# Attention with gates repeated by DMA: a slot of its own for every hand-over between engines, separate PSUM banks for the next pair's projections, and the rotation summed in PSUM

**Profiler page.** One profiled execution on the slowest core, in us unless ns is written; L12 is line 12 of the kernel. 1 busy time (PEld: TensorE's weight loads), 2 busy tenths in 40 slices (PEclk: granted clock), 3 DMA queues, 4 the chain that ended last, 5 costly groups with the idle time before them and its releaser, 6 DMA issues.

```text
span 724.9 us, 17997 instructions; the slowest of 8 cores (721.3 to 724.9 us)
## 1 busy us (share of the span) xinstructions
PE 587.1 (81%) x3809; PEld 461.8 (64%) x3809; DVE 650.8 (90%) x5456; ACT 534.1 (74%) x2260; POOL 315.9 (44%) x590
## 2 busy tenths in 40 slices
PE   4466667899976799997679998788998988989986
PEld 2343345666654566674456666567888878878876
DVE  2899999999999999999999999678888888889766
ACT  2788888888887888888788888347676676776852
POOL 1454453766754356774435775342412404216001
PEclk9999999999999999999999999979999999999999
DMA  4122212000000000000000000305345434543500
GB/s 106 34 72 72 60 35 70 2 2 2 2 1 2 2 2 2 1 2 3 2 2 1 2 3 2 97 11 96 74 91 102 99 73 93 120 80 74 101 17 15
DMA packets 18059, 29.56 MB, mean 41 GB/s; under 512 B 1824, under 2 KB 5792, under 8 KB 17952
## 3 DMA queue, kind: packets, MB, share of 16 engines
q1 hardware_dynamic: 17952, 28.41, 18.1%
HBM read 27.88 MB, written 0.52 MB: 39 GB/s over the span
## 4 chain that ended last, share of the span: by engine, by line
DVE 60%; PE 18%; ACT 9%; issue 8%; POOL 3%; DMA 1%; POOLq 0%; DVEq 0%; ACTq 0%
DVE terms L1064 9%; DVE terms L1031 8%; DVE bank L1041 8%; DVE k_scores L1056 7%; DVE terms L1044 5%; DVE terms L1051 5%; DVE coeffs L1069 4%; DVE u_sb L1207 2%; PE bank L1678 2%; PE bank L1659 2%; ACT uT_hi L902 2%; DVE smax L1225 2%; PE bank L1339 2%; PE bank L1452 2%; PE bank L1503 2%
## 5 line engine op out<-in xcount | busy, mean ns | idle before, releaser
L1432 PE MATMUL bank<-base_scores,raw 32*32 32x31 f32 (+15 forms) x896 | 131.1, 230 | 86.0 <-DVE raw L1051 70.5
L756 ACT ACTIVATE bank<-k_scores,shift 32x32 f32<-32x32 f32 x448 | 141.0, 315 | 53.5 <-DVE k_scores L1056 39.2
L1432 PEld LDWEIGHTS bank<-base_scores,raw 32*32 32x32 f32 x896 | 79.0, 135 | 158.9 <-DVE raw L1051 142.4
L765 ACT ACTIVATE k_scores<-bank,coeffs 32x31 f32<-32x31 f32 (+1 forms) x448 | 122.0, 272 | 15.4 <-PE bank L1432 5.6
L1064 DVE CUSTOM_DVE_ANT_0 terms<-k_scores,bank 32x32 f32<-32x32 f32 x446 | 113.5, 254 | 1.5 <-ACT k_scores L765 0.4
L1056 DVE SCALAR_TENSOR_TENSOR k_scores<-bank,score,shift 32x1 f32<-32x1 f32 x447 | 91.0, 204 | 0.0
L1031 DVE CUSTOM_DVE_ANT_0 terms<-k_scores,bank 32x32 f32<-32x32 f32 x447 | 88.8, 199 | 0.0
L493 POOL TENSOR_TENSOR vm<-vm 128x256 f32<-128x256 f32 (+1 forms) x32 | 23.4, 730 | 139.7 <-DVE vm L1167 138.5
L1044 DVE CUSTOM_DVE_ANT_0 terms<-k_scores,bank 32x32 f32<-32x32 f32 x447 | 80.0, 179 | 0.0
L1051 DVE CUSTOM_DVE_ANT_0 terms<-coeffs,bank 32x32 f32<-32x32 f32 x448 | 76.2, 170 | 0.0
L1041 DVE RECIPROCAL bank<-bank 32x1 f32<-32x1 f32 x448 | 73.1, 163 | 2.0 <-ACT bank L756 1.5
(11 more groups left out here) (261 smaller groups left out, 1722.9 us busy)
## 6 DMA issues: line engine op xcount, KB each, us to landing
gate_ring<-gates_dram SPq DMA_DIRECT2D x28, 512.0 KB, 7.5
wraw<-in_wsplit SPq DMA_DIRECT2D x21, 256.0 KB, 2.9
wo<-in_wo SPq DMA_DIRECT2D x16, 256.0 KB, 8.4
gate_ring<-gates_dram SPq DMA_DIRECT2D x4, 384.0 KB, 8.6
gate_ring<-gates_dram SPq DMA_DIRECT2D x4, 128.0 KB, 6.2
rows<-in_rows SPq DMA_DIRECT2D x1, 320.0 KB, 5.1
xs<-in_x SPq DMA_DIRECT2D x1, 256.0 KB, 3.2
w<-in_w SPq DMA_DIRECT2D x1, 256.0 KB, 5.4
```

Source lines behind the costliest of these rows:

```text
L756: nc.scalar.activation(by_slot(e_row[n % 2]), row(m, u), ACT.Exp, bias=shift[:, n % 2:n % 2 + 1], scale=-1.0, accum_out=z_row[n % 2]).then ...
L765: nc.scalar.activation(key_block(m)[:, u, after(u):], column_bank[:, 0:ROWS - after(u)], ACT.Identity, scale=coeffs[:, m % 2, 1, c:c + 1]) ...
L1432: nc.tensor.matmul(column_bank[:, 0:ROWS - after(u)], raw[:, n % 4, 0:1].to_broadcast([KEYS, KEYS]), base_scores[:, m % 2, after(u):ROWS], ...
```

**Old kernel.**

- time, median of 3: 726.2 us
- the profiled execution's own time: 726.68 us
- its span (slowest core; all cores 721.3 to 724.9): 724.9 us
- busy of the span: TensorE, VectorE, ScalarE, GpSimd: 587.1 us (81%), 650.8 (90%), 534.1 (74%), 315.9 (44%)
- slots of the attention: from about 475 us to: about 706 us
- TensorE clock granted between 490 and 690 us: 1.00
- VectorE's rotation of one part (L1142 to L1146), mean ns of each: 413, 279, 279, 424, 791
- VectorE per unit: maximum, gates, low part, reciprocal, mean ns: 689, 680, 761, 154

**Task.**

```
q = _rope(jnp.einsum('bsd,hdp->bhsp', x, Wq))          # rotates the first 32 of 64 dimensions
k = _rope(jnp.einsum('bsd,hdp->bhsp', x, Wk))
gv = _gate(x, Wsel_v)
v = jnp.einsum('bsd,bhse,hedp->bhsp', x, gv, Wv)
att = jax.nn.softmax(jnp.einsum('bhsp,bhtp->bhst', q, k) / np.sqrt(P), axis=-1)
o = jnp.einsum('bhst,bhtp->bhsp', att, v)
go = _gate(x, Wsel_o)
return jnp.einsum('bhsp,bhse,hepd->bsd', o, go, Wo)
```

**Patch.** In the slots, the maximum and the exponential of a unit move from its own slot to the next one (`SOFTMAX_AFTER`), the copy of the transposed weights to the one after the transposes (`MOVED_AFTER`), the turning of the output from slot 4 to 5, the low part to slot 6 and the projection from slot 5 to 7; the order of the steps within a slot changes on ScalarE and VectorE. `uT_hi` and `uT_lo` hold three pairs of units instead of two. The next pair's values use bank 4, its queries and keys bank 6, and the turned output bank 3 alone; the values come in slots 1 and 3 and the queries and keys in 2 and 4 (before: 2 and 4, 3 and 5). The copy `keys_again` comes one slot later. The rotation multiplies by the cosine in place in PSUM, keeps the sine products in `turned_by`, whose unrotated half is zero, and adds both over all 64 dimensions, instead of a copy and an add over 32. `values(1)` runs ahead of the first slot. The buffer for output weights has three slots instead of four, its loads are issued ahead of the gate loads, and `goT` lies in `x2n`. After the last unit there are 8 slots instead of 6.

```diff
...
-T_HEAD1, T_QK, T_HEAD0 = 0, (3, 5), 6
-T_VALUES = (2, 4)
-GATE_SLOTS, OUTPUT_WEIGHT_SLOTS = 2, 4
+T_HEAD1, T_QK, T_HEAD0 = 0, (2, 4), 6
+T_VALUES = (1, 3)
+VALUES_BANK, QK_BANK, TURNED_BANK = 4, 6, 3
+GATE_SLOTS, OUTPUT_WEIGHT_SLOTS = 2, 3
-WEIGHTS_AFTER, INVERTED_AFTER, OUTPUT_AFTER, TURNED_AFTER, PROJECTED_AFTER = 1, 2, 3, 4, 5
+WEIGHTS_AFTER, OUTPUT_AFTER, TURNED_AFTER, PROJECTED_AFTER = 1, 3, 5, 7
+SOFTMAX_AFTER, INVERTED_AFTER, MOVED_AFTER, GATED_AFTER, LOW_AFTER = 1, 2, 2, 5, 6
+PAIR_BUFFERS = 3
...
-rot2 = sb("rot2", [P, 2, 4, NROT])
+turned_by = sb("turned_by", [P, 2, 4, PD])
...
-uT_hi = sb("uT_hi", [P, 2, CH, 2, P], F32R)
-uT_lo = sb("uT_lo", [P, 2, CH, 2, P], F32R)
-goT = sb("goT", [P, S])
+uT_hi = sb("uT_hi", [P, PAIR_BUFFERS, CH, 2, P], F32R)
+uT_lo = sb("uT_lo", [P, PAIR_BUFFERS, CH, 2, P], F32R)
+goT = x2n[:].rearrange("p t d -> p (t d)")
...
 def head_bank(n, head):
-    return bank[3 if (n, head) == (0, 1) else 6]
+    return bank[TURNED_BANK if (n, head) == (0, 1) else QK_BANK if n == 0 or head else VALUES_BANK]
+def values_bank(h):
+    return bank[QK_BANK if h == 1 else VALUES_BANK]
...
+        if h + 1 < H:
+            sp.wait_ge(s["wo_split"], h + 1 - OUTPUT_WEIGHT_SLOTS + 1)
+            load_output_weights(h + 1)
-        if h + GATE_SLOTS < H:
-            sp.wait_ge(s["wo_split"], h + GATE_SLOTS - OUTPUT_WEIGHT_SLOTS + 1)
-            load_output_weights(h + GATE_SLOTS)
...
         for t in range(begin, end):
-            i = t - TURNED_AFTER
+            i = t - MOVED_AFTER
+            if i < UNITS and (not first or i >= 0):
+                act.wait_ge(s["p_transposed"], base + i + 1)
+                if not first or i >= 2:
+                    act.wait_ge(s["o_mm"], base + i - 1)
+                nc.scalar.copy(pT[:, i % 2, :], bank[2][:]).then_inc(s["pT_ready"], 1)
+            i = t - SOFTMAX_AFTER
+            if i < UNITS and (not first or i >= 0):
+                act.wait_ge(s["s_max"], base + i + 1)
+                if not first or i >= 2:
+                    act.wait_ge(s["p_transposed"], base + i - 1)
+                k = i % UNITS
+                nc.scalar.activation(probs[:, i % 2, :], bank[i % 2][:], ACT.Exp, bias=smax[:, k:k + 1],
+                                     accum_out=ssum[:, k:k + 1]).then_inc(s["s_exp"], 1)
+            i = t - GATED_AFTER
-                if i % 2 == 0 and (not first or i >= 4):
-                    act.wait_ge(s["y_mm"], base + i - 2)
-                nc.scalar.copy(uT_hi[:, i // 2 % 2, :, i % 2, :], u_sb[:, i % 2, :, :]).then_inc(s["uT_sb"], 1)
+                n = base + i
+                if n % 2 == 0 and n >= 2 * PAIR_BUFFERS:
+                    act.wait_ge(s["y_mm"], n - 2 * PAIR_BUFFERS + 2)
+                nc.scalar.copy(uT_hi[:, n // 2 % PAIR_BUFFERS, :, n % 2, :], u_sb[:, n % 2, :, :]).then_inc(s["uT_sb"], 1)
             i = t - OUTPUT_AFTER
+            if t == T_HEAD1 + 1 and not first:
+                keys_again(b * PAIRS + hp, 1)
-            i = t - WEIGHTS_AFTER
-            if i < UNITS and (not first or i >= 0):
-                act.wait_ge(s["p_transposed"], base + i + 1)
-                if not first or i >= 2:
-                    act.wait_ge(s["o_mm"], base + i - 1)
-                nc.scalar.copy(pT[:, i % 2, :], bank[2][:]).then_inc(s["pT_ready"], 1)
-            if t < UNITS:
-                act.wait_ge(s["s_max"], base + t + 1)
-                if not first or t >= 2:
-                    act.wait_ge(s["p_transposed"], base + t - 1)
-                nc.scalar.activation(probs[:, t % 2, :], bank[t % 2][:], ACT.Exp, bias=smax[:, t:t + 1],
-                                     accum_out=ssum[:, t:t + 1]).then_inc(s["s_exp"], 1)
-            if t == T_HEAD1 and not first:
-                keys_again(b * PAIRS + hp, 1)
-            if t == T_HEAD0 and not ending:
+            if t == T_HEAD0 + 1 and not ending:
...
-        slots(0, hp, 0, UNITS + (HEAD_SLOTS if ending else 0), hp == 0, {} if hp else {2: last_gates_moved}, ending=ending)
+        slots(0, hp, 0, UNITS + (HEAD_SLOTS if ending else 0), hp == 0, {} if hp else {3: last_gates_moved}, ending=ending)
...
     def rotate(b, hp, part):
-        x = bank[5 if (hp, part) == (0, 0) else 6][:].rearrange("p (t a r) -> p t a r", t=2, a=4)
+        x = bank[5 if (hp, part) == (0, 0) else QK_BANK][:].rearrange("p (t a r) -> p t a r", t=2, a=4)
...
         def table(t, a, z):
-        nc.vector.tensor_tensor(o[:, :, :, 0:NROT], x[:, :, :, 0:NROT], table(cos_t, 0, NROT), ALU.mult)
-        nc.vector.tensor_tensor(rot2[:, :, :, 0:hr], x[:, :, :, hr:NROT], table(sin_t, 0, hr), ALU.mult)
-        done(nc.vector.tensor_tensor(rot2[:, :, :, hr:], x[:, :, :, 0:hr], table(sin_t, hr, NROT), ALU.mult))
-        nc.vector.tensor_copy(o[:, :, :, NROT:], x[:, :, :, NROT:]).then_inc(s["qk_read"], 1)
-        nc.vector.tensor_tensor(o[:, :, :, 0:NROT], o[:, :, :, 0:NROT], rot2[:], ALU.add).then_inc(s["qk_ready"], 1)
+        nc.vector.tensor_tensor(turned_by[:, :, :, 0:hr], x[:, :, :, hr:NROT], table(sin_t, 0, hr), ALU.mult)
+        done(nc.vector.tensor_tensor(turned_by[:, :, :, hr:NROT], x[:, :, :, 0:hr], table(sin_t, hr, NROT), ALU.mult))
+        done(nc.vector.tensor_tensor(x[:, :, :, 0:NROT], x[:, :, :, 0:NROT], table(cos_t, 0, NROT), ALU.mult))
+        nc.vector.tensor_tensor(o, x, turned_by[:], ALU.add).then_inc(s["qk_ready"], 1)
+    done(nc.vector.memset(turned_by[:, :, :, NROT:], 0.0))
...
-        nc.vector.tensor_tensor(vm[:], bank[4 if h < 2 else 6][:].rearrange("p (e r) -> p e r", e=E), g, ALU.mult)\
+        nc.vector.tensor_tensor(vm[:], values_bank(h)[:].rearrange("p (e r) -> p e r", e=E), g, ALU.mult)\
...
         for t in range(begin, end):
-            i = t - TURNED_AFTER
+            i = t - SOFTMAX_AFTER
+            if i < UNITS and (not first or i >= 0):
+                k = i % UNITS
+                dve.wait_ge(s["s_mm"], base + i + 1)
+                nc.vector.tensor_reduce(smax[:, k:k + 1], bank[i % 2][:], AX, ALU.max, negate=True)\
+                  .then_inc(s["s_max"], 1)
+            i = t - INVERTED_AFTER
+            if i < UNITS and (not first or i >= 0):
+                dve.wait_ge(s["s_exp"], base + i + 1)
+                nc.vector.reciprocal(srec[:, i % UNITS:i % UNITS + 1], ssum[:, i % UNITS:i % UNITS + 1])\
+                    .then_inc(s["sum_inverted"], 1)
+            i = t - GATED_AFTER
...
-                turned = bank[3 + i % 2][:, 0:P].unsqueeze(1).to_broadcast([P, CH, P])
+                if not first or i >= 2:
+                    dve.wait_ge(s["uT_low"], base + i - 1)
+                turned = bank[TURNED_BANK][:, 0:P].unsqueeze(1).to_broadcast([P, CH, P])
+            i = t - LOW_AFTER
+            if i < UNITS and (not first or i >= 0):
+                n = base + i
+                dve.wait_ge(s["uT_sb"], n + 1)
+                nc.vector.tensor_tensor(uT_lo[:, n // 2 % PAIR_BUFFERS, :, n % 2, :], u_sb[:, n % 2, :, :],
+                                        uT_hi[:, n // 2 % PAIR_BUFFERS, :, n % 2, :].bitcast(F32), ALU.subtract)\
+                    .then_inc(s["uT_low"], 1)
-            i = t - INVERTED_AFTER
-            if i < UNITS and (not first or i >= 0):
-                dve.wait_ge(s["s_exp"], base + i + 1)
-                nc.vector.reciprocal(srec[:, i % UNITS:i % UNITS + 1], ssum[:, i % UNITS:i % UNITS + 1])\
-                    .then_inc(s["sum_inverted"], 1)
-            i = t - TURNED_AFTER
-            if i < UNITS and (not first or i >= 0):
-                dve.wait_ge(s["uT_sb"], base + i + 1)
-                pair, side_ = i // 2 % 2, i % 2
-                nc.vector.tensor_tensor(uT_lo[:, pair, :, side_, :], u_sb[:, i % 2, :, :],
-                                        uT_hi[:, pair, :, side_, :].bitcast(F32), ALU.subtract)\
-                    .then_inc(s["uT_low"], 1)
-            if t < UNITS:
-                dve.wait_ge(s["s_mm"], base + t + 1)
-                nc.vector.tensor_reduce(smax[:, t:t + 1], bank[t % 2][:], AX, ALU.max, negate=True)\
-                  .then_inc(s["s_max"], 1)
...
-            pe.wait_ge(s["qk_read" if h % 2 else "qk_low"], h)
+            pe.wait_ge(s["vm_ready"], h if h % 2 else h - 1)
+            if h % 2 == 0 and h > 2:
+                pe.wait_ge(s["qk_low"], h - 1)
-            pe.wait_ge(s["vm_ready"], h)
+            pe.wait_ge(s["qk_low"], h)
-            last = nc.tensor.matmul(bank[4 if h < 2 else 6][:], xhl[x][:, LAST_TOKENS], whl[w][:, WV + h * 512:WV + (h + 1) * 512],
+            last = nc.tensor.matmul(values_bank(h)[:], xhl[x][:, LAST_TOKENS], whl[w][:, WV + h * 512:WV + (h + 1) * 512],
     def queries_keys(b, hp, part):
-        pe.wait_ge(s["vm_ready"], 2 * (b * PAIRS + hp) + part + 1)
+        if part:
+            pe.wait_ge(s["qk_ready"], 2 * hp + 1)
+        else:
+            pe.wait_ge(s["qk_low"], 2 * hp)
+            if hp == 1:
+                pe.wait_ge(s["vm_ready"], 2)
```

(50 more changed lines are left out.)

**Effect.** Faster: a run takes 3.6% less time than it did.

The kernel after the change takes 699.97 us, the median of four runs (698.5 to 701.03), against 726.18 before: 26.2 us less, a ratio of 0.9639 with a 95% interval of 0.9617 to 0.9662. The forecast was 711 us with a range of 703 to 720: the right direction, and 11 us too little.

What follows compares the result with a forecast made beforehand. TensorE's own work was to bound the attention's slots, a pair falling from 28.7 to about 26.3 us. Seven pairs gain 16.8 us and the drain adds 1.5: 726.2 - 16.8 + 1.5 = 711 us, range 703 to 720.

Steps and rivals of the forecast that it cites:

- no engine was full before: Attention slots before the change: in 40 us TensorE was busy for 35.4 and VectorE for 34.0, at full clock.
- TensorE would become the bound: Attention slots after the change: TensorE's own work sets the pair, with VectorE and ScalarE close behind; about 26.3 us per pair.
- its own work, 25.3 us per pair, stays: Attention slots: TensorE's work of 25.3 us in each pair of heads is unchanged, out of 28.7 us per pair before.
- that crowding: Attention slots: 1 us per pair allowed because VectorE and ScalarE are nearly as full as TensorE, giving about 26.3 us.
- the rotation would save 0.6 us of VectorE per pair: Rotation of queries and keys: it goes from about 1.9 to 1.6 us, saving 0.6 us of VectorE per pair.
- The slow add: Old rotation on VectorE: a short copy and this add become one add of full width, about 1.9 to 1.6 us.
- the last pair gains nothing: Last pair of heads: nothing is prepared for a next one, and its 2.65 us slots are already TensorE's own work.
- the pipeline drains later by 1.5 us: End of the attention: the pipeline is two slots deeper, which adds about 1.5 us to the time.
- The way to the other side: Gate loads queue behind the output weights' split: 1.5 us late for each of 14 heads, about 732 us; slower given 0.07.

**Why the prediction was right in direction and too small in size.**

**The main cause.** The change makes TensorE the only bound of the attention's slots. Before, it was busy for 158.4 of the 176 us from 500 to 676 us; after, for 159.4 of 160, and the chain of waits in that stretch runs through TensorE alone. One pair of heads went from 28.67 to 25.07 us, and seven pairs give 25.2 of the 26.2 us. That TensorE sets this is shown by taking work from it: with one of the projection's three products left out, 2.05 us per pair, the kernel took 691.5 us instead of 700.0.

**Which part of the change does it.** Neither the slots nor the banks alone, but both together:

| | slots as before | slots as after |
|---|---|---|
| one bank for the next pair | 726.6 us, 28.7 per pair | 733.9 us, 29.9 to 31.3 per pair |
| two banks | 715.8 us, 26.8 per pair | 700.0 us, 25.1 per pair |

(All but the first with the new rotation, which alone, in the kernel before, measured 727.2 us; and all but the first turn the output in one bank and not in two in turn, which was not tried apart.) The second bank is worth 11 us with the old slots and 34 us with the new; the new slots cost 7 us with one bank and give 16 with two. In the kernel with one bank and the new slots TensorE's clock also fell to 0.50 for some microseconds of some pairs: at full clock a pair took 29.9 us, still 1.2 more than before, and 30.9 to 31.3 where it fell. So some of the 34 us, 3 to 4 by the spans of its cores, are clock and not waits.

A count on the program explains the table; no run isolates it. The next pair's work has six users of a bank (two values, two parts of queries and keys, two turned heads). If each needs one slot of TensorE to fill and the next slot of VectorE to empty, that is twelve slots, and a pair has eight. With two banks each has three users, six slots. With one bank TensorE waited in three slots of each pair for VectorE's last step of the same slot. VectorE taking that step earlier in the slot gave back 12 of the 34 us (721.6 us), and made the gate product late instead. The Trainium skill says, under "PSUM — Partial Sum Buffer", PSUM bank collisions raise a hardware error, that PSUM is to be guarded by bank and quarter of its partitions, or simply by bank, and not by address; this kernel does it by bank, so a hand-over frees a whole bank. No run here let two engines meet in a bank. The Trainium skill, "Perfetto Trace Analysis", Optimization Strategy, says that the same gap repeating on the engine that should be saturated "can mean there isn't enough SBUF/PSUM for the next tile to be allocated". The traces agree: in 160 us of the kernel with one bank and the new slots TensorE's matmuls waited 19.5 us for VectorE to read it (7.9, 7.4 and 4.2), and in the changed kernel, with two banks, they waited for no other engine in that stretch.

**Point by point.**

- That no engine was full before and that TensorE would become the bound: right. That its own work, 25.3 us per pair, stays: nearly. The 25.3 was read from 40 us, 1.4 pairs; over six pairs it was 158.4 / 176 x 28.67 = 25.8 us before, and 25.0 after. A part of its busy time was itself made by waits: over six pairs the first of the three products of queries and keys took 328 ns in the mean before and 281 after.
- "I allow 1 us per pair for that crowding", so 26.3 us per pair: this step failed. TensorE was idle for 0.1 us of a pair of 25.07. The pair was forecast 1.23 us too long, 0.9 by the allowance and 0.3 by the work, and over seven pairs these are 8.6 of the 11 us missed. VectorE was busy for 23.0 us of a pair (146.8 of 160 us) and ScalarE for 20.0 (127.3 of 160). The likely reason, argued and not tried apart: with 2 us of margin over the second engine, and a slot of reserve at each hand-over, every late step was caught up before TensorE needed it. The allowance is real where the margin is gone: with TensorE's work cut to 23.0 us against 22.5 of VectorE's, a pair cost 0.9 us more than its fullest engine. The size was right for another kernel than this one.
- That the rotation would save 0.6 us of VectorE per pair, and that this is part of the gain: not confirmed. Alone in the kernel before, the new rotation did take 1.68 us instead of 1.98 for each of two parts per pair, and the time stayed at 727.2 us. In the new slots the old rotation takes 1.60 us and the new one 1.67; with the old one put back there, VectorE was busy for 146.87 us instead of 146.80 of 160, and the kernel took 702.1 us (700.0 to 703.3), a range that overlaps that of the changed kernel (698.5 to 701.0). The old add took 791 ns in the mean before, where it began inside an operation of GpSimd, and 416 in the new slots, where it began ahead of one. The slow add that the forecast counted on removing was slow by its place and not by its arithmetic.
- That the last pair gains nothing: right, 2.62 us a slot against 2.65.
- That the pipeline drains later by 1.5 us: this term missed too. On the slowest cores it was 12.4 us before and 12.1 after, from the start of the last scores to the end of the last projection; the 1.8 us between this and the forecast are the second part of what was missed. Half of that is the clock: on the slowest core before, the last twelve matmuls of the projection ran in part at a granted clock of 0.50 and took 2.58 us, against 1.71 at full clock after. Between cores at full clock the drain grew by about 0.5 us, a third of the forecast. The remaining 0.6 us of the 11 are not assigned.
- The way to the other side, gate loads late behind the wait for the split of the weights: it did not happen. No wait for a gate load stands among the waits after, and gate rows landed in 7.2 us (median) against 7.5. GpSimd waited once for a load of output weights, 2.9 us, and TensorE did not wait for GpSimd.

What stays open: whether the rotation is worth anything up to about 2 us, since one slow core sets the time of each run, and how much of the 16 us of the new slots is the later projection and how much the later maximum; they were not tried apart. Nor were the third pair of buffers for the gated output and the single bank for the turned one.

**What to carry to other kernels.**

For a pipeline over engines whose programs are in order, count for each buffer the slots in which it is filled and emptied, and compare with the slots of a period, before moving any step to a later slot: more stages with too few buffers made this kernel slower by 7 us, more buffers alone gave 11 us, both together 26. In the sum, two points are measured here: with the second fullest engine 8% below the fullest, the period was the fullest engine's work to 0.1 us; with the two some 2% apart, it was 0.9 us in 23 more. Between them nothing was measured. Do not take the length of an operation from a stretch where another engine disturbed it. And look at the granted clock of each stretch before its length is put down to the program: here it hid half a microsecond of drain and added a microsecond to a pair.

**What the runs showed of the hardware.**

VectorE's add over two SBUF inputs, 128x256, took 0.41 us while GpSimd was idle (from 461.8 to 476.4 us of the kernel before), and 0.80 us when it began inside GpSimd's subtraction over two SBUF inputs, which took 1.28 us. The two adds and the subtraction in the kernel before (start, length, engine and line):

```profile
467.46 0.41 DVE L1146 TENSOR_TENSOR qk_sb<-qk_sb,rot 128x256 f32<-128x256 f32 x1
...
571.83 1.28 POOL L654 TENSOR_TENSOR wlo<-wo,whi 128x512 fp32r<-128x512 f32 x1
...
572.59 0.80 DVE L1146 TENSOR_TENSOR qk_sb<-qk_sb,rot 128x256 f32<-128x256 f32 x1
```

In the kernel with the old rotation and the new slots the same two also overlap, but the add begins first. It then took 0.41 us, and the subtraction 1.41:

```profile
565.53 0.41 DVE L1157 TENSOR_TENSOR qk_sb<-qk_sb,turned_by 128x256 f32<-128x256 f32 x1
...
565.68 1.41 POOL L662 TENSOR_TENSOR wlo<-wo,whi 128x512 fp32r<-128x512 f32 x1
```

The new add of the change, with one input in PSUM and twice the elements, took 691 or 692 ns every time, also where the subtraction ran beside it, which then kept its 1.28 us:

```profile
563.89 0.69 DVE L1156 TENSOR_TENSOR qk_sb<-bank,turned_by 128x512 f32<-128x512 f32 x1
...
564.24 1.28 POOL L662 TENSOR_TENSOR wlo<-wo,whi 128x512 fp32r<-128x512 f32 x1
```

The Trainium skill, "SBUF — State Buffer", Who interferes with whom, says that a VectorE instruction with two SBUF inputs contends with a GpSimd instruction that reads SBUF, and one with at most one SBUF input, outside VectorE's two-port modes, does not; these rows agree.

One core of the profiled run after the change had a mean granted clock of 0.674 and yet the shortest span, 695.0 us. From 200 to 300 us its clock was 0.50, and from 500 to 650 us 1.00: it ran the scan at 1.2 GHz and the slots at 2.4. In the scan VectorE is busy for 99.6 of 100 us and TensorE for 81.7, so its slower matmuls are hidden; a core's mean clock says nothing without the stretch in which it was lost.
